# Graph network kernel: one stored adjacency for every second block of edges, and weighted passes that take blocks in pairs

### What is the reference?

```python
x = layernorm(x + L0(x))   # three convolutions: mean over edges of relu(x[src] + edge_attr_16 @ emb), then two 64x64 products
x = layernorm(x + L1(x))   # two weighted passes: segment_sum(edge_weight[:, None] * x[src], dst), then relu(agg @ W1.T) @ W2.T
x = layernorm(x + L2(x))   # segment_sum(x[dst] * edge_attr_64, dst)
x = layernorm(x + L3(x))   # three attention layers over the edges, softmax per target node
```

### Which lines change?

Only the even blocks get a stored adjacency. For the odd blocks the first pass leaves out `turned_cells`, `weigh`, `adjacency` and `keep`, and ScalarE copies two numbers of each cell (target column and weight) to a new table, `notes`. A weighted pass goes through 23 pairs of an even and an odd block. The even block is multiplied as before, but its matmuls write alternately to the lower and the upper 64 partitions of a bank. The odd block is computed from its cells: TensorE fetches the node rows with the stored one-hots and three bf16 parts of the nodes, ScalarE multiplies each cell by its weight, VectorE makes the one-hot of the targets, and TensorE sums, again in two halves. SyncE issues the loads of blocks, one-hots and notes, where ScalarE issued the block loads; five block buffers stand where eight stood. The two dense stages ahead of the weighted passes also split the nodes into three bf16 parts (`rest`, `high_and_middle`, `middle`, `low`).

```diff
+PAIRS = NBK // 2
+NOTE = 2
...
-        adj = dram("adj", (NBK, P, TS * MW))
+        adj = dram("adj", (PAIRS, P, TS * MW))
+        notes = dram("notes", (PAIRS, SL, TS * NOTE))
...
-        blocks = lay(work[:], [(NGC, GC * MW)])[0] + lay(xT[:], [(NGC, GC * MW)])[0]
+        blocks = lay(work[:], [(NGC + 1, GC * MW)])[0]
         NBL = len(blocks)
+        parts_weighted, near_weighted = lay(xT[:], [(3, TS * D // 2), (RR, PC * SLW // 2)])
+        parts_weighted, near_weighted = [in_parts(x) for x in parts_weighted], [x.bitcast(B16) for x in near_weighted]
+        far_weighted, cells_weighted, notes_in = lay(scratch[:], [(R, PC * MW), (R, PC * D), (2, TS * NOTE)])
+        rests_apart = [scratch[:, i * TC * D:(i + 1) * TC * D].rearrange("p (t d) -> p t d", d=D) for i in range(3)]
         hot = sb("hot", [P, GB * G, TS], B16)
...
+            def solid(b):
+
+                return first_pass and b % 2 == 0
+
+            def solid_before(qn):
+
+                b, i = divmod(qn, NPC)
+                return NPC * ((b + 1) // 2) + (0 if b % 2 else i)
...
-                                adjacency(*two_before(b, u, it, i))
+                                earlier_piece = two_before(b, u, it, i)
+                                if solid(earlier_piece[0]):
+                                    adjacency(*earlier_piece)
...
+                            if solid(b):
+                                turned_cells(qn, k, s)
                             if first_pass:
-                                turned_cells(qn, k, s)
...
+                    def note(qn, b, i, s):
+                        m = b // 2
+                        if i == 0:
+                            wait(ac, (s_notes[m % 2], 16 * (m // 2)))
+                        nc.scalar.activation(noted[m % 2][0:SL, i * PC * NOTE:(i + 1) * PC * NOTE].rearrange("p (k w) -> p k w", w=NOTE),
+                                             payf[s][0:SL, :, D + 1:D + 1 + NOTE], ACT.Copy).then_inc(q["noted"].handle, 1)
+                        if i == NPC - 1:
+                            wait(ac, (q["noted"], NPC * (m + 1)))
+                            ac.dma_start(notes[ds(m, 1), :, :].rearrange("o p f -> (o p) f"), noted[m % 2][0:SL, :]).then_inc(s_notes[m % 2].handle, 16)
 
...
-                            if first_pass:
+                            if solid(b):
                                 weigh(qn, k, s)
-                                if i > 1:
-                                    keep(b, u, it, i - 2)
-                                elif not (isinstance(b, int) and b == 0):
-                                    keep(*after(b, u, it, -1), NPC + i - 2)
+                            elif first_pass:
+                                note(qn, b, i, s)
+                            if i > 1 and solid(b):
+                                keep(b, u, it, i - 2)
+                            elif i < 2 and b and solid(b - 1):
+                                keep(*after(b, u, it, -1), NPC + i - 2)
...
+            block_sums, cell_sums = [bank[5], bank[6]], [bank[0], bank[1]]
+            joint = [bank[3], bank[4], bank[2]]
...
+                @block.sync
+                def _(sp):
+                    def near_load(qn):
+                        m, i = divmod(qn, NPC)
+                        s = qn % RR
+                        wait(sp, (q["fetched"], qn - RR + 1))
+                        sp.dma_start(near_weighted[s], near_table[ds(2 * m + 1, 1), :, i * PC * SLW:(i + 1) * PC * SLW].rearrange("o p f -> (o p) f")
+                                     ).then_inc(s_near[s].handle, 16)
+
+                    def notes_load(m):
+                        wait(sp, (q["cells_ready"], NPC * (m - 1)), (q["far_hot_ready"], NPC * (m - 1)))
+                        sp.dma_start(notes_in[m % 2][0:SL, :], notes[ds(m, 1), :, :].rearrange("o p f -> (o p) f")).then_inc(s_notes[m % 2].handle, 16)
+
+                    def block_load(k):
+                        m, i = divmod(k, NGC)
+                        s = k % NBL
+                        wait(sp, (q["blocks_summed"], k - NBL + 1))
+                        sp.dma_start(blocks[s], adj[ds(m, 1), :, i * GC * MW:(i + 1) * GC * MW].rearrange("o p f -> (o p) f")
+                                     ).then_inc(s_block[s].handle, 16)
...
+                    for m in range(PAIRS):
+                        for i in range(NPC):
+                            if NPC * m + i + RR < pieces:
+                                near_load(NPC * m + i + RR)
+                            if i in at_blocks and NGC * m + at_blocks.index(i) + NBL < NGC * PAIRS:
+                                block_load(NGC * m + at_blocks.index(i) + NBL)
+                        if m + 2 < PAIRS:
+                            notes_load(m + 2)
...
+                    def weigh(qn):
+                        m, i = divmod(qn, NPC)
+                        if i == 0:
+                            wait(ac, (s_notes[m % 2], 16 * (m // 2) + 16))
+                        wait(ac, (q["fetched"], qn + 1), (q["cells_summed"], qn - R + 1))
+                        for c in range(PC):
+                            last = nc.scalar.activation(cellf[qn % R][0:SL, c, :], joint[qn % len(joint)][0:SL, c * D:(c + 1) * D], ACT.Copy,
+                                                        scale=notef[m % 2][0:SL, i * PC + c, 1:2])
+                        last.then_inc(q["cells_ready"].handle, 1)
+                    for qn in range(pieces):
...
+                    def fetch(qn):
+                        i, s = qn % NPC, qn % RR
+                        wait(pe, (s_near[s], 16 * (qn // RR) + 16), (q["cells_ready"], qn - len(joint) + 1))
+                        for c in range(PC):
+                            for n, part_of in enumerate(parts_weighted):
+                                last = nc.tensor.matmul(joint[qn % len(joint)][0:SLW, c * D:(c + 1) * D], near_weighted[s][:, c * SLW:(c + 1) * SLW],
+                                                        part_of[:, i * PC + c, :], start=n == 0, stop=n == 2)
+                        last.then_inc(q["fetched"].handle, 1)
+
+                    def add_cells(qn):
+                        m, i = divmod(qn, NPC)
+                        wait(pe, (q["cells_ready"], qn + 1), (q["far_hot_ready"], qn + 1),
+                             *([(q["accumulated"], before["cells", m - 2] + 1)] if i == 0 and m > 1 else []))
+                        for c in range(PC):
+                            last = nc.tensor.matmul(half(cell_sums[m % 2], c % 2), cellf[qn % R][0:SL, c, :],
+                                                    far_weighted[qn % R][0:SL, c * MW:(c + 1) * MW],
+                                                    start=i == 0 and c < 2, stop=i == NPC - 1 and c >= PC - 2)
+                        last.then_inc(q["cells_summed"].handle, 1)
+
+                    def add_piece(m, i):
+                        k = NGC * m + i
+                        s = k % NBL
+                        wait(pe, (s_block[s], 16 * (k // NBL) + 16),
+                             *([(q["accumulated"], before["block", m - 2] + 1)] if i == 0 and m > 1 else []))
+                        for c in range(GC):
+                            t = i * GC + c
+                            last = nc.tensor.matmul(half(block_sums[m % 2], t % 2), nodes[:, t, :], blocks[s][:, c * MW:(c + 1) * MW],
+                                                    start=t < 2, stop=t >= TS - 2)
+                        last.then_inc(q["blocks_summed"].handle, 1)
...
+                    for m in range(PAIRS):
+                        for i in range(NPC):
+                            qn = NPC * m + i
+                            fetch(qn)
+                            if i in at_blocks:
+                                add_piece(m, at_blocks.index(i))
+                            for n in groups_at(m, i):
+                                if n:
+                                    plain_sums(n - 1)
+                            if qn > 1:
+                                add_cells(qn - 2)
...
+                    def far_cells(qn):
+                        m, i = divmod(qn, NPC)
+                        if i == 0:
+                            wait(ve, (s_notes[m % 2], 16 * (m // 2) + 16))
+                        wait(ve, (q["cells_summed"], qn - R + 1))
+                        nc.vector.tensor_tensor(far_weighted[qn % R][0:SL, :].rearrange("p (c m) -> p c m", m=MW), bc(counts[0:SL, 1:MW + 1], [SL, PC, MW], 1),
+                                                bc(notef[m % 2][0:SL, i * PC:(i + 1) * PC, 0], [SL, PC, MW], 2), ALU.is_equal).then_inc(q["far_hot_ready"].handle, 1)
...
+                        wait(ve, (q["blocks_summed"], NGC * (m + 1)), (q["accumulated"], before["block", m]))
+                        nc.vector.tensor_tensor(w, w, half(block_sums[m % 2], 1), ALU.add).then_inc(q["half_added"].handle, 1)
+                        wait(ve, (q["half_added"], 2 * m + 1))
```

(98 more changed lines are left out.)

171 lines of the change are left out of this document (74 added, 97 removed).

### What does the profiler show before the change?

How to read it: one execution, slowest core, us unless ns; L and a number is a source line. 1 busy time by engine, 2 the same in 40 slices (tenths; PEclk the granted TensorE clock), 3 DMA queues, 4 the chain that set the end, 5 groups by cost and what they waited for, 6 DMA issues and landing times. The chain is left out here.

```text
span 12277.8 us, 247904 instructions
## 1 busy us (share of the span) xinstructions
PE 9079.1 (74%) x82847; PEld 7960.6 (65%) x82848; DVE 7900.3 (64%) x23163; ACT 4425.0 (36%) x9728; POOL 7910.9 (64%) x8013
## 2 busy tenths in 40 slices
PE   4888888888989888886666666666666666666665
PEld 4777777776878788884555555455555555555554
DVE  6777777777989811105666666666666666666667
ACT  2545554454444300002333333333333333333332
POOL 5666666663767564551777777477777747777773
PEclk9888888888999999896555555555555555555555
DMA  4666666665989777672333333233333323333332
GB/s 140 185 185 183 185 185 186 183 176 151 260 223 254 208 262 258 222 261 67 95 95 96 96 96 96 64 94 96 96 96 96 96 64 94 96 96 96 96 96 53
DMA packets 1267061, 1740.59 MB, mean 142 GB/s; under 512 B 234569, under 2 KB 1001892, under 8 KB 1265547
## 3 DMA queue, kind: packets, MB, share of 16 engines
q1 hardware_dynamic: 610634, 718.01, 18.9%
q10 hardware_dynamic: 400704, 723.04, 18.7%
q0 software_dynamic: 254464, 283.59, 12.5%
HBM read 1366.51 MB, written 357.22 MB: 140 GB/s over the span
## 5 line engine op out<-in xcount | busy, mean ns | idle before, releaser
L2043 POOL DMA_INDIRECT rows<-gat_table,wgt x2457 | 2339.1, 952 | 962.3 <-issue 747.9
L2043 POOL DMA_INDIRECT Y<-gat_table,wgt x2394 | 2281.1, 953 | 729.6 <-issue 729.6
L937 POOL DMA_INDIRECT bins<-scratch,slots x1288 | 1316.6, 1022 | 960.5 <-issue 672.4
L2056 PE MATMUL scores<-ident,rep 128*128 128x128 f32 x2436 | 611.0, 428 | 1093.4 <-ACT rep L2139 1093.4
L2056 PE MATMUL scores<-ident,scratch 128*128 128x128 f32 x2415 | 605.7, 428 | 1030.3 <-ACT scratch L2139 1030.3
L2097 PE MATMUL bank<-sel,msg 128*72 128x32 f32 x9702 | 1308.6, 309 | 0.0
L1280 ACT ACTIVATE xT<-xT 112x256 f32<-112x256 f32 x1716 | 711.5, 415 | 1529.6 <-DVE xT L1122 1092.7
L2097 PEld LDWEIGHTS bank<-sel,msg 128*72 128x72 f32 x9702 | 1215.6, 237 | 44.5
L2056 PEld LDWEIGHTS scores<-ident,rep 128*128 128x128 f32 x2436 | 471.8, 223 | 1149.7 <-ACT rep L2139 1149.7
L1117 DVE TENSOR_TENSOR xT<-counts,xT 112x480 f32<-112x480 f32 x1716 | 1113.7, 649 | 118.6 <-issue 92.9
L1004 PE MATMUL bank<-xT 112*64 112x120 f32 (+1 forms) x13728 | 1166.1, 280 | 27.5 <-ACT xT L1280 26.3
(11 more groups left out here) (265 smaller groups left out, 19105.6 us busy)
## 6 DMA issues: line engine op xcount, KB each, us to landing
work<-in_dst_rows SPq DMA_DIRECT2D x693, 448.0 KB
xT<-bins ACTq DMA_DIRECT2D x1716, 119.0 KB
adj<-work ACTq DMA_DIRECT2D x598, 240.0 KB
work<-adj ACTq DMA_DIRECT2D x184, 780.0 KB
xT<-adj ACTq DMA_DIRECT2D x184, 780.0 KB
work<-near_table SPq DMA_DIRECT2D x1118, 128.0 KB
near_table<-work SPq DMA_DIRECT2D x598, 128.0 KB
bins<-zeros ACTq DMA_DIRECT2D x46, 1547.0 KB
```

The lines of the kernel that those rows point to most:

```text
L937: nc.gpsimd.indirect_dma_start(bins, bass.IndirectOffsetOnAxis(slots[u % 2][:, r * G + j:r * G + j + 1], 0), binf[r][:, j, :], None).then_ ...
L2043: nc.gpsimd.indirect_dma_start(rows[s][:, j, :], None, gat_table, bass.IndirectOffsetOnAxis(edge_sources[:, g * G + j:g * G + j + 1], 0)). ...
L2056: last = nc.tensor.transpose(score_banks[s % 2][:, j * P:(j + 1) * P], reps[s % 2][:, j, :], ident[:])
```

### What were the times without the change?

| what | value |
| --- | --- |
| median of 3 runs | 12265.7 us (12251.78 to 12268.37) |
| the profiled execution | 12279.62 us, span 12277.8 us |
| busy in the span: PE, PEld | 9079.1 us (74%), 7960.6 us (65%) |
| busy in the span: VectorE, ScalarE, GpSimd | 7900.3 us (64%), 4425.0 us (36%), 7910.9 us (64%) |
| read from and written to DRAM | 1366.51 MB, 357.22 MB |

### What happened to the run time?

The kernel now needs 3.9% less time.

The changed kernel takes 11778.5 us (median of 4 runs, 11771.47 to 11788.45) against 12264.2 us before: a ratio of 0.9606, interval 0.959 to 0.9623, 486 us less. 11870 us had been forecast. The profiled execution's span fell from 12277.8 to 11780.1 us, by 497.7 us.

The account below looks back on a forecast made before the run. The prediction took TensorE to limit the weighted passes and GpSimd's scatter to hold the first convolution's blocks. Savings of 184 - 15 + 230 = 399 us off 12266 us gave 11870 us, range 11690 to 12080 us.

Parts of the forecast that it names:

- both halves of the sum: The two savings forecast: 184 us in the two weighted passes and 230 us in the first convolution.
- A pair at 22 us with its stalls: Weighted passes: an even and an odd block together cost TensorE about 22 us instead of 26, saving 184 us.
- About 15 us for the splits of the nodes: Dense stages ahead of the weighted passes: splitting the nodes into bf16 parts gives back about 15 us.
- About 54 us a block in the first convolution: First convolution: GpSimd's scatter holds a block at about 54 us instead of 59, 5 us x 46 = 230 us saved.
- Over 1.1 us a piece of an odd block: First convolution: dropped work and the wait for weighing alone would save this on 299 pieces, some 340 us.
- The strongest way to slower: Weighted-pass halves don't overlap, pairs cost about 30 us, lower clock eats first convolution's gain: 12465 us; slower had chance 0.06.

### Why was the prediction right, and what made up the gain?

486 us less were measured where 396 us less had been forecast. Direction and size were right, the time lay inside the range, but both halves of the sum were too small: the weighted passes by a term that was mis-sized, the first convolution by a wrong reason.

- **The main cause** has two parts of about the same size, 236 us in the weighted passes and 265 us in the first convolution. The weighted passes gained because their f32 sums alternate between the two halves of a bank. Before, a block of 104 f32 records took 10.85 us. With all sums of the changed kernel in one half, the two passes took 717 and 719 us, against 486 and 485 us with the alternation and 600 and 607 us before. With the alternation put alone into the kernel before, they took 425 and 424 us, and the whole kernel 11915.0 us, 351 us less than before. The first convolution gained 265 us because every second block no longer makes its adjacency. The passes pay 122 us for that, which is the price of the odd blocks' cells beside the halves: 359 - 122 + 265 is 502 us, against 498 us in the profiled spans (the dense stages took 3 us of it). So the alternation is worth 351 of the 486 us by itself, and all the rest of the change 135 us.
- **A pair at 22 us with its stalls.** The forecast took 61 ns for an f32 record and 39 ns for a fetch from the second convolution and added a us of stalls, so 184 us for 46 pairs. The mechanism was right; the term was mis-sized, by the stalls. A pair takes 20.5 us inside a pass, since TensorE has no stall left (100 of 100 us busy, 1912 records in 100 us): an f32 record takes 75 ns in sums of cells and 51 ns in sums of blocks, 63 ns in the mean, and the fetches 38 ns. Over whole passes a pair fell from 26.3 to 21.1 us, so the passes gave 236 us. TensorE's wait for VectorE's add, 1.4 us a block before, is gone too, as other work now fills it.
- **What a page says of the halves.** The Trainium skill's "TensorEngine Tiling (Array Packing)", in its section on the theoretical speedup, gives up to 2x where a small dimension is at most 64. The trace agrees: 104 ns a record in one half, 53 ns in two (5.55 us for 104), 1.95x.
- **About 15 us for the splits of the nodes.** They cost 3 us: 4.3 us in the dense stage ahead of the first pass, nothing in the one between the passes, where ScalarE, VectorE and GpSimd had idle time.
- **About 54 us a block in the first convolution, because GpSimd's scatter stays.** This step came near in size and failed in its reason. It counted 205 us of idle time before the scatters in 600 us as a cost of theirs, with only the 54 us for ScalarE to be saved, and so took 5 us off each of the 46 blocks. Measured are 5.6 us (58.7 us before, 53.1 us as the mean of 60.0 and 46.2 us after), and 265 us for the stage and not 230 us. But of the 151 us that were to stay only 73 us were fixed: 240 stretches of 0.3 us, one before nearly every scatter but a block's first, and they are 0.3 us after the change as well. The other 78 us were one stretch of 7.5 to 8.8 us before the first scatter of each block. After the change, with 316 scatters in 600 us instead of 280, these are 1.3 to 8.5 us long and 48 us together, which a fixed cost could not be. And of the wait for ScalarE, which was to go, 28 of 54 us are still there. About 3 us a block came from each, so that the sum came out near is luck. GpSimd's own time is about 47 us a block, an estimate from 36 us busy and 35 transfers with 0.3 us before each. The profile does not name what the long stretch waits for.
- **Over 1.1 us a piece of an odd block for TensorE's products, VectorE's one-hot and the wait for ScalarE's weighing, if GpSimd did not hold it.** An odd block lost 12.5 us, 0.96 us a piece, but the engines' work was less than half of it. With constant products put back into the odd blocks the kernel took 64 us more (by the ratios, 0.9658 against 0.9606), with VectorE's one-hot alone 97 us, with ScalarE's scaling and copying alone 20 us, with all three 113 us. With the whole chain back, each engine waiting for the other but the stores still left out, 222 us. So of 265 us about 113 are work, about 109 the waits from engine to engine (one-hot, scaling, product, copy), and about 40 the stores: work and stores without waits were 39 us above work alone. The forecast had named one of these waits without a time of its own, and the stores not at all.
- **The strongest way to slower**, that the halves would not overlap in the weighted pass, did not happen. Its price was right: with all sums in one half a pair took 30.7 us (392 of 1279 records in 100 us) where about 30 us had been named, and the pass 717 us against 600 us before. The lower clock that was to come with it did not eat the first convolution's gain: from 1200 to 1800 us the mean granted clock was 0.87 before and 0.85 after.

What stays open: an even block takes 1.3 us more than before, and no run tells why. The shares of the first convolution are rough. In the traces the stage ended at 2566.0 us in the changed kernel, and at 2601.0 us in the kernel with all sums in one half, whose code for this stage is the same (odd blocks of 46.2 and 47.5 us). Read from the end of the stage, above the first of these two, the products alone add 70 us, the one-hot 91 us, scaling and copying 47 us, all three 130 us, all three with the stores 183 us, and the whole chain without the stores 226 us. With a spread of 35 us between two kernels of the same code, work is 95 to 130 us, the waits some 100 us, the stores some 50 us, and scaling and copying alone can't be told from nothing.

### What carries over to other kernels?

When a TensorE stage sums into 64 partitions, alternate the products between the two halves first, alone, and time that; here it was one small edit that gave 351 us, and it would have shown that the larger restructuring costs the stage something. When work is taken out of a loop of engines that run in program order, count the waits that it caused as well as its busy time: with all busy time put back as work that nobody waits for, less than half of the gain was lost. Idle time that the profile gives to no one is no cost of the instruction behind it until something shows that it stays; sort it by length first: here the stretches of 0.3 us stayed, and those of 7.5 us and more shrank.

### What was not expected of the hardware?

- A transfer share of 0.81 at 263 GB/s was no sign of a limit near 325 GB/s: the same loads of 780 KB moved 375 GB/s at a share of 1.00 when they were wanted faster. The Trainium skill's "DMA: Bandwidth & Descriptors", in its section "Bandwidth", gives some 358 GB/s to each core where both cores of a memory domain stream, and 435 GB/s as the ceiling of the fabric; here one core ran alone, and the 375 GB/s of the trace lie between.
- Faster matmuls came with a lower clock. In the weighted pass of the kernel before, TensorE stood 1.4 us in each block of 13 us for VectorE's add, and the granted clock was 1.00 (2.4 GHz); in the changed pass it has no idle time, at 1.00 as well. With the halves alone it stands 1.7 us in each block of some 9 us, the mean clock is 0.88, a mix of 2.4 and 1.2 GHz, and blocks of the same 104 records take 5.55 us (at 1.00) or 7.21 us (at 0.76).
- With products put back into the odd blocks their clock was 0.94 to 0.97, against 0.82 to 0.96 in the changed kernel, and 88 more records made a block only 3.4 us longer. How much of that is the clock's doing no run separates.
- The weight loads of 128 x 64 f32 last 137 ns each, and records follow each other at 51 ns when they alternate between column halves, so by these records two to three of them overlap; in one half they last 137 ns as well, and the records follow each other at 104 ns.
